# Another order of every engine's step, gates in five uneven batches, the head rsqrt on VectorE

## The chip, the cores and the metric

One core of a Trainium2 chip runs the kernel. The metric is the device time in microseconds of one execution. The five engines named here are TensorE (PE in the profile), VectorE (DVE), ScalarE (ACT), GpSimd (POOL) and SyncE (SP, which only issues DMAs here). Each runs its own instruction stream in order, and they wait for each other by semaphores.

## The reference

`x` and `ctx` are 128 sequences of 64 tokens of 128 numbers, in fp32. Four residual blocks follow each other, each on the layer norm `n(x)` over the last axis:

```
A: x = x + mlstm(q=n(x), k=v=ctx)      # 4 heads of 32; input and forget gates from q, ctx, ctx
       log_f = log_sigmoid(forget gate); running sum over the 64 tokens; causal decay
       D = exp(log_D - max log_D); C = (q k^T / sqrt(32)) * D
       h = C v / (max(|sum C|, exp(-max log_D)) + 1e-6); layer norm of each head, times a scale
B: x = x + fp8(clip(n(x))) W^T + bias  # each value rounded to 3 mantissa bits
C: hid = tanh(n(x) W_p^T); p = 64 * sigmoid(hid V_p^T)
       scores over the 4 tokens of ctx around p, softmax, times exp(-(s - p)^2 / 2)
       x = x + weighted sum of those tokens of ctx
D: x = x + sigmoid(xr W_r^T) * (relu(xk W_k^T)^2 W_v^T)
       xr and xk mix n(x) with the n(x) of the token before
```

## The kernel before, in words

The 8192 tokens are 64 tiles of 128 (two sequences each); four tiles make a group, so there are 16 groups (`NG`), and one instruction mostly does a group, 128 partitions by 512 columns. All of `x` and `ctx` stays in SBUF (`x_all`, `ctx_all`). SyncE loads two groups, all weights, and then more groups.

A group passes eleven stages. Stages 0 and 1 take the statistics of A's layer norm (`bn_stats` on VectorE, `rstd_a` as a power on GpSimd, `normed_a` on ScalarE). Stage 2, the *front*, transposes `normed_a` and `ctx` on TensorE, makes the gates' preactivations (`gate_cols`) and `ctx W_a` (`kw_all`). SyncE then spreads `gate_cols` with 8 small DMAs a group into `gate_rows`, so that a row holds one sequence and head. The *chain* (`chain_start`, `chain_log`, `chain_rows`) works out the log forget gates, their running sum and maximum on VectorE for four groups at a time, splits the result in three bf16 parts (`parts`), and SyncE spreads those to the groups (`group_parts`, 3 DMAs each). Stage 5 makes the scores, the decay by matmuls with `group_parts` (`decay_product`) and an Exp, and `weights`; stages 5 and 6 the heads, their sum of squares, `h_var` (L1071), `h_rstd` as two powers on GpSimd (L538, L542), `h_n`, `h_s` and the addition to `x_all`. Stage 7 is B: norm, clamp (L1079), exponent by a bit mask (L1096), `magic`, `x_q`, and the product. Stage 8 is C from the norm to `att`; stages 9 and 10 are the window's sum, the addition, and D.

The program runs 26 steps. In step i every stage with skew k works on group i - k, so up to eleven groups are in work at once. The order of the pieces within one engine's step is written by hand, as in this head of VectorE's step:

```
def step(i):
    if works(i, 8):
        g = i - 8
        dve.wait_ge(ffn_in_psum, g + 1)
        dve.tensor_tensor(x_all[:, g, :, :], ffn_ps..., ALU.add)
```

The eight PSUM banks each have a few users: bank 0 holds the transposed q, `ctx W_a` and half of the scores, bank 1 the transposed ctx, the gates and the other half, banks 2 and 3 the decay and then the heads, bank 4 B's transposes and product, bank 5 C's transposes, window scores, positions and window sum, bank 6 the hidden layer and the transposed attention, bank 7 all of D. A product into a bank waits until its last content has been read.

## Time and profile before

| | us |
|---|---|
| median of 3 runs | 528.65 (528.25 to 528.85) |
| the profiled execution | 528.52 |
| its span in the trace | 526.8 |
| TensorE busy | 387.4 |
| VectorE busy | 319.3 |
| GpSimd busy | 294.6 |
| ScalarE busy | 282.6 |
| mean granted clock of TensorE | 0.815 of 2.4 GHz |

The span runs from the first to the last instruction in the trace; the execution's time holds what lies around it. Busy is the time in which an engine had an instruction at work. The granted clock is the share of TensorE's full 2.4 GHz, on a mean over levels of 2.4 and 1.2 GHz. In the profile a line L is a line of the kernel before; `<-` behind an idle time names what ended it.

### The profile page before, as it was taken

The page shows a single profiled execution, that of the slowest core. Times are in us where ns is not written, and L with a number is a line of the kernel's source. Part 1 is how long each engine was busy: PE and PEld are TensorE (multiplying, and loading weights), DVE is VectorE, ACT ScalarE, POOL GpSimd, SP SyncE. Part 2 cuts the span into 40 slices and gives each one's busy share as a digit, 9 for nine tenths or more (in the row PEclk, how much of TensorE's full clock was granted, in tenths as well). Part 3 has the DMA queues.
Part 4 walks back from the last instruction along what each step waited for, and adds up shares of the span by engine and source line. Part 5 has one row for each costly group of instructions (what it writes and reads, how often), then busy time and mean ns, then how long its engine had stood idle before and what let it go on. Part 6 is the DMA issues. An engine that isn't in the chain of part 4 may idle for free.

```text
span 526.8 us, 12932 instructions
## 1 busy us (share of the span) xinstructions
PE 387.4 (74%) x4436; PEld 284.8 (54%) x4454; DVE 319.3 (61%) x1185; ACT 282.6 (54%) x671; POOL 294.6 (56%) x388
## 2 busy tenths in 40 slices
PE   2237359779597979886979897868987877775655
PEld 1124136547384757654857665746665655653633
DVE  1311543346966867689649577896978868736330
ACT  2215423235356776774468776537576576565530
POOL 2363100664448576775467776667787786843321
PEclk9999655565566898897598999778999989879776
DMA  4212221110101010200100000001000000000000
GB/s 114 81 41 59 66 61 41 44 41 1 45 18 39 6 44 22 61 4 12 31 4 21 4 22 23 2 12 30 22 2 22 22 2 22 21 2 21 22 20 20
DMA packets 31779, 15.12 MB, mean 29 GB/s; under 512 B 4731, under 2 KB 31714, under 8 KB 31714
## 3 DMA queue, kind: packets, MB, share of 16 engines
q1 hardware_dynamic: 31714, 14.30, 9.7%
q8 instruction: 35, 0.57, 0.4%
q14 instruction: 30, 0.25, 0.2%
HBM read 8.85 MB, written 4.19 MB: 25 GB/s over the span
## 4 chain that ended last, share of the span: by engine, by line
issue 37%; POOL 21%; PE 19%; DVE 11%; ACT 7%; SPq 3%; DMA 1%; POOLq 1%; DVEq 0%; ACTq 0%
POOL h_rstd L542 3%; POOL h_s L587 2%; POOL x_all L600 2%; PE banks L1338 2%; POOL clipped L568 2%; ACT normed_b L694 2%; PE banks L1347 2%; ACT normed_c L673 2%; POOL x_all L606 2%; PE banks L1348 2%; POOL k_act L549 2%; POOL rstd_a L497 1%; POOL rstd_d L531 1%; POOL rstd_b L511 1%; PE banks L1463 1%
## 5 line engine op out<-in xcount | busy, mean ns | idle before, releaser
L538 POOL TENSOR_TENSOR h_rstd<-h_var,half_power 128x8 f32<-128x8 f32 x16 | 27.2, 1698 | 31.9 <-DVE h_var L1071 31.9
L673 ACT ACTIVATE normed_c<-x_all,shift_c,rstd_c 128x128 f32<-128x128 f32 x64 | 26.4, 483 | 19.7 <-DVE shift_c L980 19.6
L1347 PE MATMUL banks<-w_mix,x_now 128*128 128x128 f32 x128 | 31.7, 337 | 1.6 <-ACT k_relu L715 1.6
L1338 PEld LDWEIGHTS banks<-vp_col,hid 100*128 100x128 f32 x128 | 17.1, 208 | 26.8 <-ACT hid L709 26.8
L793 ACT ACTIVATE normed_a<-x_all,shift_a,rstd_a 128x128 f32<-128x128 f32 x64 | 26.2, 489 | 8.8 <-DVE shift_a L861 8.7
L1348 PE MATMUL banks<-w_mix,x_prev 128*128 128x128 f32 x128 | 30.3, 326 | 0.0
L728 ACT ACTIVATE normed_d<-x_all,shift_d,rstd_d 128x128 f32<-128x128 f32 x64 | 26.3, 482 | 5.5 <-DVE shift_d L1089 5.5
L595 POOL TENSOR_TENSOR pg<-prob,gauss 128x256 f32<-128x256 f32 x16 | 11.6, 726 | 31.4 <-DVE prob L1187 31.4
L1338 PE MATMUL banks<-vp_col,hid 100*128 100x1 f32 x128 | 18.5, 265 | 12.8 <-ACT hid L709 12.8
L765 ACT ACTIVATE prob<-scm,neg_max 128x64 f32<-128x64 f32 x64 | 17.0, 336 | 18.5 <-DVE neg_max L1158 18.5
L1347 PEld LDWEIGHTS banks<-w_mix,x_now 128*128 128x128 f32 x128 | 24.5, 239 | 4.4 <-issue 4.4
L662 ACT COPY ctx_t<-banks 128x512 f32<-128x512 f32 x16 | 9.3, 580 | 32.8 <-PE banks L1255 32.8
L694 ACT ACTIVATE normed_b<-x_all,shift_b,scale_b 128x128 f32<-128x128 f32 x64 | 26.4, 485 | 0.7 <-DVE shift_b L1021 0.7
L542 POOL TENSOR_TENSOR h_rstd<-h_var,half_power 128x8 f32<-128x8 f32 x16 | 26.3, 1643 | 0.0
L492 POOL TENSOR_TENSOR var_eps_a<-mv_a,eps_col 128x4 f32<-128x4 f32 x16 | 3.2, 200 | 40.9 <-DVE mv_a L1004 40.8
L1255 PE MATMUL banks<-ident,ctx_all 128*128 128x128 f32 x64 | 15.4, 386 | 14.4 <-DVE v_mean L869 9.6
L600 POOL TENSOR_TENSOR x_all<-x_all,y 128x512 f32<-128x512 f32 x16 | 20.3, 1270 | 9.5 <-DVE y L1181 9.5
L999 DVE BATCH_NORM_STATS2 stats_a<-x_all 128x6 f32<-128x128 f32 x64 | 13.8, 279 | 19.1 <-DMA x_all<-in_x_dram 19.1
L1270 PE MATMUL banks<-ctx_t,w_t 128*128 128x512 f32 x32 | 25.2, 881 | 0.0
L587 POOL TENSOR_TENSOR h_s<-h_n,head_scale 128x512 f32<-128x512 f32 x16 | 25.2, 1575 | 0.0
L1348 PEld LDWEIGHTS banks<-w_mix,x_prev 128*128 128x128 f32 x128 | 24.9, 241 | 0.0
L555 POOL TENSOR_TENSOR off<-iota_half,pos_fl 128x256 f32<-128x256 f32 x16 | 9.8, 612 | 26.1 <-DVE pos_fl L1141 25.6
(206 smaller groups left out, 1243.3 us busy)
## 6 DMA issues: line engine op xcount, KB each, us to landing
x_all<-in_x_dram SPq DMA_DIRECT2D x16, 256.0 KB, 2.9
ctx_all<-in_ctx_dram SPq DMA_DIRECT2D x16, 256.0 KB, 3.3
out_dram<-x_all SPq DMA_DIRECT2D x16, 256.0 KB, 2.3
gate_rows<-gate_cols SPq DMA_DIRECT2D x128, 2.0 KB
group_parts<-parts SPq DMA_DIRECT2D x48, 20.0 KB, 1.8
w_raw<-in_L_ffn_weight_fp_dram SPq DMA_DIRECT2D x1, 64.0 KB
w_raw<-in_L_xattn_W_a_dram SPq DMA_DIRECT2D x1, 64.0 KB
w_raw<-in_L_ffn_W_r_dram SPq DMA_DIRECT2D x1, 64.0 KB
```

The lines of the kernel that those rows point to most:

```text
L538: pool.tensor_tensor(h_rstd[:, 0:8], h_var[:, 0:8], half_power[:, 0:8], ALU.pow).then_inc(h_rstd_ready, 1)
L542: pool.tensor_tensor(h_rstd[:, 8:16], h_var[:, 8:16], half_power[:, 8:16], ALU.pow).then_inc(h_rstd_ready, 1)
L587: pool.tensor_tensor(h_s[:, :, :], h_n[:, :, :].rearrange("p (j h) d -> p j (h d)", h=NH), head_scale[:, :].unsqueeze(1).to_broadcast([P, ...
L600: pool.tensor_tensor(x_all[:, g, :, :], x_all[:, g, :, :], y[:, :].rearrange("p (j d) -> p j d", j=TPG), ALU.add)\
L673: act.activation(normed[C_][:, j, :], x_all[:, g, j, :], ACT.Identity, bias=shift[C_][:, j:j + 1], scale=rstd[C_][:, j:j + 1]).then_inc(no ...
L694: act.activation(normed[B_][:, j, :], x_all[:, g, j, :], ACT.Identity, bias=shift[B_][:, j:j + 1], scale=scale_b[:, j:j + 1]).then_inc(nor ...
L728: act.activation(normed[D_][:, j, :], x_all[:, g, j, :], ACT.Identity, bias=shift[D_][:, j:j + 1], scale=rstd[D_][:, j:j + 1]).then_inc(no ...
L793: act.activation(normed_a[g % 2][:, j, :], x_all[:, g, j, :], ACT.Identity, bias=shift_a[g % 2][:, j:j + 1], scale=rstd_a[g % 2][:, j:j + ...
L1270: pe.matmul(bank_q[:, :], w_t[:, WA, :], ctx_t[g % RING][:, :], start=True, stop=True).then_inc(kw_in_psum, 1)
L1338: last = pe.matmul(z_ps[:, j:j + 1], hid[:, P * j:P * j + P], vp_col[:, :], start=True, stop=True)
L1347: pe.matmul(bank[7][:, tokens], x_now[:, tokens], w_mix[:, 0, :], start=True, stop=False)
L1348: last = pe.matmul(bank[7][:, tokens], x_prev[:, 2 * j:2 * j + 2, :], w_mix[:, 1, :], start=False, stop=True)
```

## The change

Every operation becomes a function, called with `works(i, skew)` from a step in which the order of the calls is new on each of the engines. The skews now are 22 to 37 for the computing engines (with the loads at 0, the stores at 84) over a loop of 100 steps, of which 22 to 52 hold work for them. The fronts follow a table `FRONT`, the gate chains a table `CHAIN` of 2, 3, 4, 4 and 3 groups, each chain working only on the partitions of its groups. On TensorE `wait_read_out` takes the waits for a bank from a record of what last read it.

Operations that differ:

- `h_rstd` is worked out on VectorE from an integer seed with two refinement steps (eight operations of 16 columns), and a factor of 0.375 is left to `head_scale`.
- the floor of the head sums: ScalarE takes their Abs, and VectorE one maximum.
- B's rounding: `magic` comes from an Abs on ScalarE and a tensor_scalar on GpSimd, in place of the bit mask and a product on VectorE; the clamp goes to GpSimd.
- C: `off` is gone, ScalarE squares `dist` with a bias; `att` is gone, the division by the softmax's sum is in the addition, four operations of 128 columns.
- C's transposes and positions move from bank 5 to bank 6.

```diff
+    FRONT = [0, 0, 1, 1, 2, 3, 4, 5, 6, 7, 8, 9, 10, 11, 12, 13]
+    CHAIN = [0, 2, 5, 9, 12]
+    CHAIN_GROUPS = [[0, 1], [2, 3, 4], [5, 6, 7, 8], [9, 10, 11, 12], [13, 14, 15]]
+    STEPS = 100
 # SyncE
             def step(i):
+                if works(i, 84):
+                    store(i - 84)
+                for c in chains(i, 14):
+                    spread_parts(c)
+                for g in fronts(i, 0):
+                    load(g)
                 if i == 0:
-                    load(0)
-                    load(1)
                     load_weights()
-                    load(2)
-                    load(3)
-                for g in front_groups(i):
+                for g in fronts(i, 11):
                     spread_gates(g)
-                    if g + SG < NG:
-                        load(g + SG)
-                if chain_of(i) is not None:
-                    spread_parts(chain_of(i))
...
 # GpSimd
-                    pool.tensor_tensor(h_rstd[:, 0:8], h_var[:, 0:8], half_power[:, 0:8], ALU.pow).then_inc(h_rstd_ready, 1)
...
-                    pool.tensor_tensor(h_rstd[:, 8:16], h_var[:, 8:16], half_power[:, 8:16], ALU.pow).then_inc(h_rstd_ready, 1)
...
-                    pool.tensor_tensor(off[:, :, :], iota_half_group, pos_fl[:, :].unsqueeze(2).to_broadcast([P, TPG, S]), ALU.subtract)\
...
+            def b_clamp(g):
...
+                pool.tensor_scalar(clipped[:, :], normed[B_][:, :, :].rearrange("p j d -> p (j d)"), FP8_MAX, -FP8_MAX, ALU.min, ALU.max)\
...
+            def b_magic(g):
...
+                pool.tensor_scalar(magic[:, :], b_abs_x[:, :], FP8_MAX * ROUND_E4M3, 1.5 * E4M3_MIN_NORMAL * ROUND_E4M3, ALU.min, ALU.max)\
...
 # ScalarE
+                act.activation(abs_sum[:, :].rearrange("p (k c) -> p k c", k=2), sums, ACT.Abs).then_inc(abs_sum_ready, 1)
...
+                act.activation(b_abs_x[:, :], normed[B_][:, :, :].rearrange("p j d -> p (j d)"), ACT.Abs, scale=ROUND_E4M3).then_inc(b_abs_ready, 1)
...
 # VectorE
+            def h_newton(g):
+
+                dve.wait_ge(h_var_ready, g + 1)
+                dve.tensor_scalar(h_seed[:, :].bitcast(I32), h_var[:, :].bitcast(I32), -0.5, RSQRT_SEED, ALU.mult, ALU.add)\
+                    .then_inc(newton_step, 1)
+                dve.wait_ge(newton_step, 8 * g + 1)
+                dve.tensor_tensor(h_square[:, :], h_seed[:, :], h_seed[:, :], ALU.mult).then_inc(newton_step, 1)
...
+                dve.scalar_tensor_tensor(out=h_rstd[:, :], in0=h_slope[:, :], scalar=1.5, in1=h_near[:, :], op0=ALU.add, op1=ALU.mult)\
+                    .then_inc(newton_step, 1)
...
+                for j in range(TPG):
+                    dve.scalar_tensor_tensor(out=x_all[:, g, j, :], in0=bank[5][:, P * j:P * j + P], scalar=rden[:, j:j + 1],
+                                             in1=x_all[:, g, j, :], op0=ALU.mult, op1=ALU.add).then_inc(stage_c_done, 1)
```

The order of the calls in a step, with their skews (a chain or a front by its table):

```
TensorE  q_transposes 25, receptance 37, ctx_transposes 25, positions 33, value 37, window_sum 35,
         key_weights 26, decay_0 28, decay_1 28, x4_transposes 36, window_scores 33, c_transposes 32,
         x_q_transposes 30, scores_01 28, scores_23 28, att_transposes 34, key 36, ffn 30,
         gates_transpose 26, heads_0 28, heads_1 28, gate_products 25, hidden 32
VectorE  v_mean_copy 27, c_max 34, c_stats 32, chain_split 28, h_norm 29, d_shift 36, h_spread 29,
         c_ends 34, h_newton 29, c_shift 32, h_apply 29, b_add 31, chain_abs 27, d_gate 37, c_add 35,
         a_shift 23, b_round 30, a_stats 22, chain_z 27, c_pos 33, c_sum 34, chain_log 27, b_stats 29,
         d_mix 36, d_stats 35, weigh_1 28, weigh_0 28, chain_max 27, b_shift 29, c_edges 33
ScalarE  chain_exp 27, z_tanh 33, chain_floor 28, ctx_copy 25, kw_copy 26, decay_exp_0 28, decay_exp_1 28,
         d_copies 36, c_copy 32, x_q_copy 30, c_outside 33, a_norm 24, att_copy 34, c_gauss 33,
         k_relu_copy 36, b_norm 29, head_sums 28, head_squares 28, c_prob 33, gates_copy 25,
         hid_tanh 32, b_abs 29, r_tanh_copy 36, q_copy 24, d_norm 35, c_norm 31
GpSimd   h_scale 29, a_add 29, c_dist 33, v_center 28, d_add 37, b_rstd 29, d_rstd 35, d_square 36,
         a_rstd 22, b_clamp 29, c_rstd 31, c_weigh 33, b_magic 29, b_shifted 29
```

## Rows read from the trace of the kernel before

**Rows 1.** Page, parts 1 and 4: busy us by engine; chain by engine.

```profile
PE 387.4 (74%) x4436; PEld 284.8 (54%) x4454; DVE 319.3 (61%) x1185; ACT 282.6 (54%) x671; POOL 294.6 (56%) x388
...
issue 37%; POOL 21%; PE 19%; DVE 11%; ACT 7%; SPq 3%; DMA 1%; POOLq 1%; DVEq 0%; ACTq 0%
```

**Rows 2.** Windows by step: busy of PE, PEld, DVE, ACT, POOL; clock, DMA.

```profile
81.60:99.90 18.30, 15.10 (x174) 10.39 (x173) 5.17 (x20) 5.46 (x12) 7.92 (x7) 0.50 0.21 60
...
170.79:195.78 24.99, 22.25 (x301) 17.00 (x299) 17.77 (x68) 17.91 (x44) 16.35 (x20) 0.92 0.09 27
...
300.70:324.40 23.70, 20.38 (x285) 15.48 (x282) 17.56 (x61) 17.30 (x42) 16.54 (x18) 0.93 0.05 14
...
324.39:350.58 26.19, 18.38 (x222) 14.60 (x220) 24.22 (x81) 12.88 (x32) 16.07 (x18) 0.84 0.04 12
...
350.58:372.35 21.77, 19.92 (x248) 15.67 (x249) 16.61 (x60) 14.32 (x36) 16.52 (x18) 0.80 0.10 25
...
393.10:413.93 20.83, 16.43 (x260) 12.52 (x256) 16.77 (x60) 13.90 (x34) 16.54 (x18) 1.00 0.05 15
...
475.00:494.60 19.60, 13.83 (x108) 10.59 (x109) 9.05 (x36) 10.11 (x25) 6.59 (x9) 0.83 0.05 15
...
494.60:509.30 14.70, 8.14 (x62) 5.86 (x62) 6.54 (x19) 5.81 (x14) 4.17 (x5) 0.88 0.06 18
...
509.30:522.00 12.70, 7.79 (x30) 5.53 (x30) 1.42 (x2) 2.85 (x5) 2.30 (x2) 0.60 0.07 21
```

**Rows 3.** Timeline of the SyncE queue, start: start us, duration us, instruction.

```profile
23.49 5.55 SPq L379 DMA_DIRECT2D gate_rows<-gate_cols  x8
...
37.51 5.37 SPq L379 DMA_DIRECT2D gate_rows<-gate_cols  x8
...
70.09 7.58 SPq L390 DMA_DIRECT2D group_parts<-parts  x12
```

**Rows 4.** Timeline of TensorE: the first two decay products.

```profile
77.83 0.64 PE L1241 MATMUL banks<-row_cols,group_parts 96*64 96x512 bf16 x2 [0.47 <-issue]
...
96.12 0.64 PE L1241 MATMUL banks<-row_cols,group_parts 96*64 96x512 bf16 x2 [1.84 <-DVE h_n L1132]
```

**Rows 5.** Groups of instructions on VectorE by form: busy us, mean ns.

```profile
L1079 DVE TENSOR_SCALAR clipped<-normed_b 128x512 f32<-128x512 f32 x16 | 6.8, 427 | 9.3 <-ACT normed_b L694 9.3
...
L1214 DVE TENSOR_TENSOR att<-pg,rden 128x256 f32<-128x256 f32 x16 | 16.4, 1024 | 0.5 <-POOL pg L595 0.5
...
L1071 DVE SCALAR_TENSOR_TENSOR h_var<-h_ss,norm_q 128x16 f32<-128x16 f32 x16 | 2.8, 176 | 1.5
...
L838 DVE TENSOR_SCALAR w_mix<-banks,one_less_mu 128x128 f32<-128x128 f32 x1 | 0.4, 351 | 0.0
...
L992 DVE TENSOR_TENSOR x_all<-banks,x_all 128x512 f32<-128x512 f32 x16 | 10.8, 675 | 11.2 <-PE banks L1299 11.0
```

**Rows 6.** Groups by form on GpSimd.

```profile
L538 POOL TENSOR_TENSOR h_rstd<-h_var,half_power 128x8 f32<-128x8 f32 x16 | 27.2, 1698 | 31.9 <-DVE h_var L1071 31.9
...
L568 POOL TENSOR_TENSOR clipped<-clipped,magic 128x512 f32<-128x512 f32 x16 | 20.3, 1269 | 0.0
...
L555 POOL TENSOR_TENSOR off<-iota_half,pos_fl 128x256 f32<-128x256 f32 x16 | 9.8, 612 | 26.1 <-DVE pos_fl L1141 25.6
...
L458 POOL TENSOR_SCALAR iota_half<-iota 128x64 f32<-128x64 f32 x1 | 0.4, 389 | 0.1
```

**Rows 7.** Groups by form on ScalarE.

```profile
L777 ACT COPY x_q_t<-banks 128x512 bf16<-128x512 bf16 x16 | 9.4, 585 | 17.3 <-PE banks L1410 17.2
...
L793 ACT ACT_TABLE_LOAD x1 | 1.3, 1283 | 6.7 <-DVE shift_a L861 6.7
```

**Rows 8.** Source lines 1172 and 1164: ns minimum/median/maximum.

```profile
L1172 DVE TENSOR_SCALAR edge<-pos_fl x16: 159/1229/1236, 143.9 to 494.5; 128x4 f32<-128x4 f32 x16
...
L1164 DVE TENSOR_TENSOR x_q<-clipped,magic x16: 680/1477/1519, 114.4 to 474.3; 128x512 bf16<-128x512 f32 x16
```

**Rows 9.** Window of the group loads at the start.

```profile
15.00:17.00 2.00, 0.00 (x0) 0.00 (x0) 1.79 (x11) 0.00 (x0) 0.00 (x0) 1.00 0.99 293
```

More of the change, by code:

```diff
@@ L411, in _ @@
-            steps(step)
+            for i in range(STEPS):
+                step(i)
             sp.wait_ge(stored, 16 * NG)
@@ L457, in make_constants @@
                                allow_small_or_imprecise_dtypes=True))
-                then(pool.tensor_scalar(iota_half[:, :], iota[:, :], 0.5, None, ALU.add))
                 for quad in range(3):
@@ L610, in _ @@
+            for i in range(STEPS):
+                step(i)
         @block.scalar
@@ L811, in _ @@
+            for i in range(STEPS):
+                step(i)
         @block.vector
@@ new lines, in x4_transposes, with key @@
+            def x4_transposes(g):
+                wait_read_out(7)
+                pe.wait_ge(normed_ready[D_], TPG * g + TPG)
+                for j in range(TPG):
+                    last = pe.transpose(bank[7][:, P * j:P * j + P], normed[D_][:, j, :], ident[:, :])
+                last.then_inc(x4_in_psum, 1)
+                read_out[7] = ((x_k_ready, g + 1),)
+            def key(g):
+                wait_read_out(7)
+                pe.matmul(bank[7], w_t[:, WK, :], x_k[:, :], start=True, stop=True).then_inc(k_in_psum, 1)
+                read_out[7] = ((k_relu_ready, g + 1),)
@@ L1476 @@
+            for i in range(STEPS):
+                step(i)
 _INS = ['x', 'ctx_1024', 'L0_xattn_igate_kernel', 'L0_xattn_igate_bias', 'L0_xattn_fgate_kernel',
```

1840 lines of the change are left out of this document (951 added, 889 removed).

## The prediction

> **What bounds the kernel now.** I read first the page's busy shares and its chain of waits. No engine is full: TensorE works 387 of 526.8 us, the others 283 to 319, and 37% of the chain is "issue", time in which no engine's work was the cause [rows 1]. A kernel that no engine fills is bound by how its in-order queues wait for each other. So I cut the trace into its own steps, from one `y` (the last VectorE operation of a group) to the next, and looked at each engine's busy time in them [rows 2]. The reader should see four kinds of step. While the pipeline fills, a step is 18.3 us and TensorE is busy for 15.1 of it, but at a granted clock of 0.50, so its 2.4 GHz work is about half of that. A step with everything in it, the front of a new group too, is 23.7 us with TensorE at 20.4 (clock 0.93), VectorE 17.6, ScalarE 17.3, GpSimd 16.5: TensorE idles 3.3 us in it. The same step without a front is 20.8 us with TensorE at 16.4: 4.4 us idle. And in the drain a step with stages 8 to 10 alone is 19.6 us with TensorE busy for 13.8 and VectorE for 9.1: there nothing is full and the step is one long dependency chain, mainly stage 8, in which one group goes from `normed_c` to `att` through every engine within one step. A step with a gate chain is 26.2 us, the next 21.8; VectorE's busy time is 24.2 against 16.6, so a chain costs VectorE 7.6 us and the step 4.4 [rows 2]. Then I read the start: SyncE issues the 8 spreads of a group in some 5.5 us, for group 0 from 23.5 and for group 1 from 37.5, and `group_parts` from 70.1 [rows 3]; the first decay product runs at 77.8, the next one 18.3 us later [rows 4].
>
> **The change, part by part.**
>
> *Engine work.* TensorE keeps its matmuls: about 20 us in a full step. VectorE loses the clamp and the two passes for `magic` (3 x 0.43), `att` (1.02) and two of the floor operations (2 x 0.16 by the 16-column row): 2.6 us. It gains the eight operations of `h_newton` (8 x 0.176 = 1.4) and `c_add` in four parts of 128 columns from PSUM in place of one of 512: the nearest row is 0.351 for 128 columns from PSUM, so 4 x 0.35 - 0.68 = 0.7 at most; a quarter of 0.68 each would be nothing. Net -0.5 (bounds -1.2 and -0.5) [rows 5]. GpSimd loses both `h_rstd` powers (2 x 1.70) and `off` (0.61), and gains `b_clamp` and `b_magic`, tensor_scalar on 512 columns, which the trace does not show. Bounds: the one tensor_scalar on GpSimd took 0.39 for 64 columns, so 0.39 from below and 8 x 0.39 = 3.1 from above; I take 1.2, by the 512-column additions at 1.27: the width is the same. GpSimd goes from 16.5 to 14.9 (13.3 to 18.7 with the bounds) [rows 2, 6]. ScalarE gains `b_abs` (0.59 as the 512-column copy) and `head_sums` (at most that): 17.3 to about 18.0 [rows 2, 7]. So engine sums move little; TensorE stays the fullest.
>
> ScalarE's Abs is new. The trace has one table load, 1.28 us, for Copy, Identity, Exp, Square, Tanh and Relu [rows 7], so they share a table; no row has Abs. The Trainium skill (ScalarE: Activation LUTs, Table sets: the hidden batching unit) says that abs is a filler in every set, by which it costs no load.
>
> *The chain h_var to h_n.* Now it waits for 3.4 us of powers on GpSimd; then 1.4 us of busy time and small gaps, which I put at 0.3 in all, on VectorE: 1.7 us shorter. While the pipeline fills, decay product g+1 waits for `h_n` of g. But both halves of the scores now stand behind both decay products, where heads 0 and 1 stood ahead of them; at the low clock they take about 1.6 us. So I leave a fill step at 18.3.
>
> *The order.* Stage 8 (`normed_c` to `att`) was in one step; now its pieces lie at skews 31 to 35, and D's two products at 36 and 37. I walked a full step by its orders, with the durations of the trace and TensorE as the clock. Decays begin 6.7 us into TensorE's step; `h_apply` (after c_max, c_stats, h_norm, h_spread, h_newton) is done at 3.5. `x4_transposes` stands at 8.6, `d_gate` is done at 5.5. Copies, `d_mix` and `d_stats` end at 13.1, `weigh_1` and `weigh_0` at 14.4, and `gates_transpose` and the heads, which need them, begin at 15.5. VectorE's step needs some 19 us, ScalarE's is short of its limit by a microsecond, and TensorE's own 19.7 us end the step. No engine waits long, and what is late next is `c_norm`, last in ScalarE's step, at 6.7 of the next, still before `c_transposes` at 10. I add 1.8 us for what the walk leaves out and take 21.5 for a full step (23.7 now) and 18.5 for one without front (20.8 now) [rows 2].
>
> *The price of that walk* is VectorE against GpSimd. The 4-column `edge` takes 0.16 us at least and 1.23 in the median, `x_q` 0.68 and 1.48 [rows 8]: something holds them about as long as one GpSimd operation takes. The eight small operations of `h_newton` are as exposed as `edge`; I priced them free and have one hit of 1.1 us inside my 1.8. The Trainium skill (SBUF — State Buffer, Who interferes with whom) says the pair of ports that VectorE and GpSimd share is an exclusive lock, held for the whole instruction; the trace agrees with 1.23 against 0.16 us. This speaks against the change.
>
> *Gates in five batches.* The first batch needs two groups, not four. SyncE now issues ten loads ahead of the first spread: eight groups of 0.52 MB, behind the weights, take 14 us at the 293 GB/s of [rows 9], and hide behind the gates. Gates of group 0: between 23.5 and the 37.5 of the second now; I take 33, because a_norm of groups 2 and 3 and GpSimd's constants now stand ahead. `spread_parts(0)` still stands behind the spreads of five groups: 33 + 5 x 5.5 = 60.5, and two DMAs and a landing, 4: the first decay product at 64.5 (bounds 55 and 77.8) [rows 3, 4]. A batch costs the same whatever its rows: 7.6 us of VectorE, five times in place of four, in two neighbouring steps. And for batches 1 to 3 the parts are issued in the step whose decay products need them, behind a spread of 5.5 us. I charge 5 us each, by the 4.4 of now.
>
> *More steps.* From the first decay product to the last there are 25 steps (28 to 52) where 21 stood (5 to 25), but with the last group's work spread thinner.
>
> **The sum.** Start 64.5. Steps 28 to 31: 4 x 18.3 + one chain 5 = 78.2. Steps 32 to 36, one stage more in each, 20.5 on average (between the 18.3 of a fill step and the 25.0 of a nearly full one now), and two chains: 112.5. Steps 37 to 39: 3 x 21.5 + 5 = 69.5. Steps 40 to 43: 4 x 18.5 = 74. Steps 44 to 51 have no heads: three at 14.7 and five at 12.7, the two last rows of [rows 2], as bank 7's chain x4, key, receptance, value, `y` is all that is left: 107.6. From the last `y` to the end 526.8 - 522.0 = 4.8. In all 511.1 of span, against 526.8: 3.0% less. The profiled execution took 528.52 with a span of 526.8, and the median is 528.65, so 1.8 is added: 512.9; I say 512.
>
> **The rivals.**
>
> *A, faster still: the clock.* The granted clock is 0.50 in the fill and 0.92 from 171 us on [rows 2]. If the denser order has it at the high level from step 28, four steps lose 4 us (TensorE's 15.1 would be 7.6, and the rest of the chain stays) and five lose 2.5: 28 us less, 484. Against it: fill steps have the same wait for `h_n`.
>
> *B, no change: the depth eats the gain.* If each of the eight drain steps keeps a long chain, 14.7 in all and not 12.7 in five, 10 us come back, and 5 more if the first decay starts at 70: 527, about what it was. For it: the drain steps now, 19.6 with little in them [rows 2].
>
> *C, slower: VectorE's step becomes the bound through held operations.* Place: `h_newton`, `c_shift`, `h_apply` in VectorE's step, beside `b_magic` and `b_shifted` on GpSimd, on the path to the next decay product. Price: two or three holds of 1.07 (1.23 - 0.16) in the eight operations and 1.9 more for each tensor_scalar if it is at 3.1. It decides from 1.0 us a group: 16 x 1.0 = 16 us is the whole gain. With 2.2 us: 512 + 35 = 547.
>
> *D, the change doesn't do what it says*: Abs loads a table. Two Abs a group, a load at 1.28 before and behind each: 4 x 1.28 x 16 = 82 us, 594 at worst; by the skill's page it does not occur.
>
> **How the numbers follow.** My forecast (499 to 525) 0.50, A 0.19, B 0.12, C 0.17, D 0.02. The predicted time is 512. What a measurement of this kernel can tell from no change is 0.2%, 1.1 us. Faster by over 0.2% are the forecast, A and a third of B: 0.73; within 0.2% a third of B, 0.05 with the edge of C; slower 0.22. The range 488 to 537 leaves out the better half of A and the worse part of C and D, two in ten; the forecast's own is 499 to 525.
>
> **What would show it.** First decay product near 64 us. Full steps of 21 to 22 us with TensorE busy for 19 or more; front-less ones below 19.5. `h_newton` 1.7 us long where GpSimd rests; if its members' means exceed 0.4 us, C is at work. GpSimd's tensor_scalar at 1.2. One table load. Eight drain steps near 13 us. The prediction is wrong if full steps stay at 23 us or more (C, or a wait that my walk missed), if a chain step costs over 10 us, or if `gate_rows` issues come after 50 us for group 1.

## The result, and the profile after

The kernel after takes 478.5 us (median of four runs, 477.4 to 483.8) against 528.5 (528.0 to 528.9): a ratio of 0.9075, 95% interval 0.9006 to 0.9143. I had predicted 512 with a range of 488 to 537, so the sign was right and the size was not: 50 us came off where I had 16. In all that follows a ratio leaves out slow runs, in which the granted clock is lower at the same work; where it and a median differ (new_order_old_ops, warm_fill, deeper), the ratio times 528.5 decides, and since the profiles of newton_on_pool, warm_fill and deeper are of such runs, their step lengths are given with the clock.

The profiled execution took 477.7 us with a span of 475.6. The page, parts 1 and 4, against [rows 1]:

```profile
PE 366.5 (77%) x4454; PEld 271.6 (57%) x4454; DVE 322.8 (68%) x1288; ACT 289.9 (61%) x705; POOL 249.3 (52%) x372
...
POOL 34%; issue 31%; PE 16%; SPq 7%; DVE 5%; DMA 3%; ACT 2%; POOLq 1%; DVEq 0%; ACTq 0%
```

The busy sums say little: VectorE is 3.5 us fuller, GpSimd 45 emptier. TensorE, with the same matmuls (some records are missing from the trace of before), is busy 21 us less. The work is the same; its granted clock is higher (mean 0.851 here, 0.815 before).

Windows by step, columns as in [rows 2]. Up to the fifth line a step runs from one first decay Exp to the next, in the drain from one `y` to the next. The lines are steps 28 and 30 of the fill, a full step (37), one with a chain and without front (39), one without either (41), and four of the drain.

```profile
68.87:84.72 15.85, 13.65 (x172) 9.70 (x171) 6.07 (x27) 5.45 (x13) 2.12 (x2) 0.61 0.01 2
107.31:125.00 17.69, 16.34 (x187) 11.87 (x186) 7.35 (x20) 8.16 (x18) 4.94 (x8) 0.58 0.02 6
248.84:267.21 18.37, 18.37 (x279) 14.29 (x278) 15.15 (x61) 17.07 (x44) 13.24 (x17) 1.00 0.05 11
286.76:311.87 25.11, 18.14 (x248) 13.61 (x246) 23.94 (x86) 14.57 (x38) 12.61 (x17) 0.83 0.06 16
330.94:348.05 17.11, 16.05 (x252) 12.79 (x251) 15.81 (x64) 14.32 (x35) 13.39 (x18) 1.00 0.06 18
415.81:426.36 10.55, 9.23 (x94) 7.11 (x96) 6.73 (x27) 9.76 (x26) 4.83 (x6) 1.00 0.10 26
436.18:446.01 9.83, 6.55 (x64) 4.94 (x66) 5.22 (x17) 4.64 (x11) 3.50 (x4) 1.00 0.10 28
446.01:458.52 12.51, 8.59 (x46) 6.11 (x46) 3.88 (x16) 4.37 (x10) 3.52 (x4) 0.73 0.07 21
458.52:470.82 12.30, 7.64 (x30) 5.99 (x30) 1.43 (x2) 3.12 (x6) 2.30 (x2) 0.70 0.08 23
```

Three things are to be seen. In the full step TensorE is busy for all of 18.37 us: TensorE waits for nothing. In the step without front it idles 1.06 us; most of it (0.88) is the wait for `h_n`. And the two steps at 9.83 and 12.51 have the same loop of stage D; what differs most is the clock, 1.00 and 0.73.

The SyncE queue at the start, against [rows 3], and TensorE's first two decay products, against [rows 4]:

```profile
32.86 11.52 SPq L366 DMA_DIRECT2D gate_rows<-gate_cols  x16
...
58.50 5.38 SPq L366 DMA_DIRECT2D gate_rows<-gate_cols  x8
63.92 3.75 SPq L376 DMA_DIRECT2D group_parts<-parts  x6
```

```profile
67.14 0.59 PE L1488 MATMUL banks<-causal,ident_bf 128*128 128x512 bf16 x1 [9.47 <-DMA group_parts<-parts]
...
83.52 0.39 PE L1488 MATMUL banks<-causal,ident_bf 128*128 128x512 bf16 x1 [0.81 <-DVE h_n L1160]
```

Groups by form on VectorE, GpSimd and ScalarE, against [rows 5 to 8]; busy us, then mean ns of one:

```profile
L1145 DVE TENSOR_TENSOR h_square<-h_near 128x16 f32<-128x16 f32 x16 | 12.8, 802 | 0.5
L1135 DVE TENSOR_TENSOR h_square<-h_seed 128x16 f32<-128x16 f32 x16 | 8.3, 521 | 0.5
L1137 DVE TENSOR_TENSOR h_excess<-h_square,h_var 128x16 f32<-128x16 f32 x16 | 5.8, 362 | 0.6
L1142 DVE SCALAR_TENSOR_TENSOR h_near<-h_bend,h_seed 128x16 f32<-128x16 f32 x16 | 2.8, 175 | 0.5
L1277 DVE SCALAR_TENSOR_TENSOR x_all<-banks,rden,x_all 128x128 f32<-128x128 f32 x64 | 17.9, 342 | 2.1 <-PE banks L1604 2.1
L1190 DVE TENSOR_TENSOR x_q<-clipped,magic 128x512 bf16<-128x512 f32 x16 | 15.9, 993 | 0.0
L1243 DVE TENSOR_SCALAR edge<-pos_fl 128x4 f32<-128x4 f32 x16 | 2.7, 172 | 0.6
L548 POOL TENSOR_SCALAR clipped<-normed_b 128x512 f32<-128x512 f32 x16 | 10.3, 645 | 16.8 <-ACT normed_b L743 16.4
L556 POOL TENSOR_SCALAR magic<-b_abs_x 128x512 f32<-128x512 f32 x16 | 10.1, 631 | 15.0 <-ACT b_abs_x L751 14.0
L751 ACT ACTIVATE b_abs_x<-normed_b 128x512 f32<-128x512 f32 x16 | 10.0, 625 | 0.0
L657 ACT ACT_TABLE_LOAD x1 | 1.3, 1283 | 16.7 <-DVE shift_a L989 16.7
```

The eight operations of `h_newton` sum to 2.8 us a group (the means of all eight), not the 1.4 that I priced: the other 1.4 are holds, by which I mean that an operation of VectorE lasts until the GpSimd operation beside it ends. Other holds went: `edge` has a mean of 0.17 us for 0.83 before, `x_q` 0.99 for 1.19. There is one table load, so Abs costs none.

The way from `h_var` to `h_n`, in a step without front of before and then of after:

```profile
404.23 0.17 DVE L1071 SCALAR_TENSOR_TENSOR h_var<-h_ss,norm_q 128x16 f32<-128x16 f32 x1
407.75 0.69 DVE L1132 TENSOR_TENSOR h_n<-banks,h_rstd 128x512 f32<-128x512 f32 x1 [0.19 <-POOL h_rstd L542]
```

```profile
342.53 0.17 DVE L1126 SCALAR_TENSOR_TENSOR h_var<-h_ss,norm_q 128x16 f32<-128x16 f32 x1
346.22 0.69 DVE L1160 TENSOR_TENSOR h_n<-banks,h_rstd 128x512 f32<-128x512 f32 x1
```

From the end of the one to the start of the other it is 3.4 us before and 3.5 after: the new operations alone make this way no shorter. The mean over the 16 groups falls all the same, from 4.8 to 3.1 us. In nine groups of before (`h_n` from 135 to 342 us) `h_apply` stood behind other work of VectorE and began 0.8 to 4.7 us after the powers were done.

### The profile page after: what moved, and what is told of

The parts are those of the page before. It is cut to its first block, busy times and chain, and to the rows that moved or that the text cites. A ratio compares the mean times of both kernels' runs of the same rounds, so it can differ in the third digit from the quotient of the medians.

```text
span 475.6 us, 13080 instructions
## 1 busy us (share of the span) xinstructions
PE 366.5 (77%) x4454; PEld 271.6 (57%) x4454; DVE 322.8 (68%) x1288; ACT 289.9 (61%) x705; POOL 249.3 (52%) x372
## 3 DMA queue, kind: packets, MB, share of 16 engines
q1 hardware_dynamic: 31714, 14.30, 11.5%
## 4 chain that ended last, share of the span: by engine, by line
POOL 34%; issue 31%; PE 16%; SPq 7%; DVE 5%; DMA 3%; ACT 2%; POOLq 1%; DVEq 0%; ACTq 0%
SPq L366 6%; POOL k_act L587 3%; POOL clipped L563 3%; POOL x_all L541 3%; POOL h_s L534 3%; POOL x_all L593 2%; PE banks L1463 2%; POOL rstd_b L483 2%; PE banks L1515 2%; POOL pg L580 2%; POOL v_aug L522 2%; POOL rstd_c L502 2%; PE banks L1524 2%; POOL rstd_d L514 2%; POOL magic L556 2%
## 5 line engine op out<-in xcount | busy, mean ns | idle before, releaser
L743 ACT ACTIVATE normed_b<-x_all,shift_b,scale_b 128x128 f32<-128x128 f32 x64 | 26.3, 482 | 19.4 <-DVE shift_b L1182 19.4
L1488 PE MATMUL banks<-causal,ident_bf 128*128 128x512 bf16 x32 | 13.9, 434 | 31.0 <-DMA group_parts<-parts 20.0
L471 POOL TENSOR_TENSOR rstd_a<-var_eps_a,half_power 128x4 f32<-128x4 f32 x16 | 16.3, 1019 | 39.9 <-ACT normed_a L657 39.0
L534 POOL TENSOR_TENSOR h_s<-h_n,head_scale 128x512 f32<-128x512 f32 x16 | 20.8, 1297 | 28.1 <-DVE h_n L1160 28.1
L1463 PE MATMUL banks<-q_t,ctx_t 32*64 32x64 f32 x1024 | 34.4, 252 | 0.0
L766 ACT ACTIVATE normed_c<-x_all,shift_c,rstd_c 128x128 f32<-128x128 f32 x64 | 26.3, 483 | 12.9 <-DVE shift_c L1217 12.9
L1463 PEld LDWEIGHTS banks<-q_t,ctx_t 32*64 32x64 f32 x1024 | 31.9, 159 | 2.5 <-issue 1.6
L1418 PE MATMUL banks<-ident,normed_a 128*128 128x128 f32 x64 | 15.3, 385 | 21.4 <-ACT normed_a L657 19.8
L1620 PE MATMUL banks<-x_k,w_t 128*128 128x512 f32 x32 | 19.9, 707 | 14.8 <-DVE x_k L1304 14.8
L1096 DVE SCALAR_TENSOR_TENSOR weights<-banks,decay 128x512 f32<-128x512 f32 x16 | 10.7, 668 | 30.3 <-PE banks L1463 30.3
L593 POOL TENSOR_TENSOR x_all<-x_all,y 128x512 f32<-128x512 f32 x16 | 20.3, 1268 | 16.6 <-DVE y L1313 16.6
L1418 PEld LDWEIGHTS banks<-ident,normed_a 128*128 128x128 f32 x64 | 10.9, 199 | 29.9 <-issue 27.6
L1313 DVE SCALAR_TENSOR_TENSOR y<-r_tanh,banks 128x512 f32<-128x512 f32 x16 | 10.9, 682 | 22.4 <-PE banks L1639 22.4
L1515 PE MATMUL banks<-v_aug,weights 64*64 64x33 f32 x512 | 23.7, 254 | 0.0
```

The costliest lines, as they stand in the source:

```text
L534: pool.tensor_tensor(h_s[:, :, :], h_n[:, :, :].rearrange("p (j h) d -> p j (h d)", h=NH), head_scale[:, :].unsqueeze(1).to_broadcast([P, ...
L593: pool.tensor_tensor(x_all[:, g, :, :], x_all[:, g, :, :], y[:, :].rearrange("p (j d) -> p j d", j=TPG), ALU.add)\
L743: act.activation(normed[B_][:, j, :], x_all[:, g, j, :], ACT.Identity, bias=shift[B_][:, j:j + 1], scale=scale_b[:, j:j + 1]).then_inc(nor ...
L766: act.activation(normed[C_][:, j, :], x_all[:, g, j, :], ACT.Identity, bias=shift[C_][:, j:j + 1], scale=rstd[C_][:, j:j + 1]).then_inc(no ...
L1418: last = pe.transpose(bank_q[:, P * j:P * j + P], normed_a[g % 2][:, j, :], ident[:, :])
L1463: last = pe.matmul(score_ps[h % 2][half, h // 2, j, :], ctx_t[g % RING][head, tokens], q_t[g % RING][head, tokens], start=True, stop=True)
```

## The experiments

Each is compared with the kernel before, measured beside it; its distance to the kernel after is taken to 478.5. The profiles show the mechanism, the medians and ratios the size. Left-out lines of a diff are marked by three dots.

### The parts of the change, put back one at a time

**Powers on GpSimd.** The head rsqrt becomes two powers of 8 columns again, at the head of GpSimd's step.

```diff
+            def h_power(g):
...
+                pool.tensor_tensor(h_rstd[:, 0:8], h_var[:, 0:8], half_power[:, 0:8], ALU.pow).then_inc(newton_step, 1)
+                pool.tensor_tensor(h_rstd[:, 8:16], h_var[:, 8:16], half_power[:, 8:16], ALU.pow).then_inc(newton_step, 1)
...
+                if works(i, 29):
+                    h_power(i - 29)
...
-                if works(i, 29):
-                    h_newton(i - 29)
```

> After, with the head rsqrt put back as two powers on GpSimd, at the head of its step. Theory 1 (the way from h_var to h_n sets only the steps in which TensorE waits for h_n; it is 3.4 us of powers against 2.8 us of held small operations, so 0.6 to 1 us longer a group): 478.5 plus 10 to 16, 488 to 495. Rival 1 (GpSimd, 3.4 us fuller in a step, becomes late): plus 2 us or more a group, over 510. Rival 2 (the eight held operations cost as much as the powers): within 2 us of 478.5.

Measured 527.2 us, ratio 0.996 (0.992 to 1.000): the whole gain is gone, and rival 1 holds. GpSimd's timeline and VectorE's in a step without front show why:

```profile
379.03 0.73 POOL L588 TENSOR_TENSOR pg<-prob,gauss 128x256 f32<-128x256 f32 x1 [1.42 <-DVE prob L1243]
379.85 0.61 POOL L564 TENSOR_SCALAR magic<-b_abs_x 128x512 f32<-128x512 f32 x1
380.61 1.26 POOL L571 TENSOR_TENSOR clipped<-clipped,magic 128x512 f32<-128x512 f32 x1
381.83 1.65 POOL L532 TENSOR_TENSOR h_rstd<-h_var,half_power 128x8 f32<-128x8 f32 x1
383.44 1.64 POOL L533 TENSOR_TENSOR h_rstd<-h_var,half_power 128x8 f32<-128x8 f32 x1
```

```profile
378.69 0.17 DVE L1135 SCALAR_TENSOR_TENSOR h_var<-h_ss,norm_q 128x16 f32<-128x16 f32 x1
...
385.12 0.69 DVE L1143 TENSOR_TENSOR h_n<-banks,h_rstd 128x512 f32<-128x512 f32 x1 [6.08 <-POOL h_rstd L533]
```

`h_n` comes 6.3 us behind `h_var` (3.5 in after): 3.3 of powers, 3.0 of work queued ahead of them. I had counted the powers and not the queue in front of them. TensorE's waits for `h_n` are 49.1 us in all where after has 11.0, by the list of its waits:

```profile
PE banks L1469 <- DVE h_n L1143: 49.1, 14, 6.2
```

**The powers in a better place**, ahead of `c_weigh`:

```diff
+                if works(i, 28):
+                    h_power(i - 28)
                 if works(i, 33):
                     c_weigh(i - 33)
```

> After with the head rsqrt as two powers on GpSimd, but ahead of c_weigh, magic and the magic sum in GpSimd's step, where in the run before this one they stood behind these. There h_n came 6.3 us behind h_var, 3.3 of it powers and 2.9 the work queued ahead of them; in after it is 3.5 us. Theory 2 (all time on the loop counts): h_n 3.5 to 4.2 us behind h_var, so within 0.7 us a group of after, 478 to 492. Rival (the 3.3 us of GpSimd's time cost by themselves, or the work pushed back is late in its turn): 505 or more.

Measured 500.7 us, 0.949 (0.943 to 0.956), between the two. `h_n` stands 3.4 us behind `h_var`, as in after, and still it costs 22 us: `pg`, `magic` and the sum of `clipped` and `magic` stand behind 3.3 us of powers, `x_q` now waits for the sum (2.8 us in all) and is held longer (1.40 us for 0.99). A step without front is 19.54 us for 17.11. That the work behind the powers makes the loss is read from this trace; no run separates it.

**Clamp and magic on VectorE**, behind the next `h_apply`, without the Abs (`b_clamp` here is the clamp and the exponent mask):

```diff
+                if works(i, 30):
+                    b_clamp(i - 30)
                 if works(i, 31):
                     b_add(i - 31)
+                if works(i, 30):
+                    b_magic(i - 30)
```

> After, with clamp, exponent mask and magic put back on VectorE behind h_apply of the next step, and no Abs on ScalarE. VectorE gets 1.3 us more a group, GpSimd 1.24 less, ScalarE 0.6 less. Theory 1 (TensorE ends a full step, VectorE is not the bound): plus 0 to 0.5 us a group, 478 to 487. Rival (VectorE is the bound and every microsecond on it counts): 16 x 1.3 = 21 more, 499.

Measured 496.2 us, 0.940 (0.935 to 0.945), 17.7 above after: the rival, nearly. VectorE's work in a step without front is 17.2 us of 19.5 (15.8 of 17.1 in after), and `x_q` and `pos`, which follow, run beside GpSimd's sum and are held for 1.65 and 1.23 us. VectorE still idles 2.3 us of the step (1.7 for `abs_sum`), and the clock in it is 0.91 for 1.00: that VectorE is what ends the step is not shown.

**Both put back**, in the new order (the powers in the better place):

> The order, the five batches and the pipeline of after, with both moved pieces put back: the head rsqrt as two powers on GpSimd in the better place (this alone took 500.7), clamp and magic on VectorE (this alone 496.2), each against 478.5. Theory A (the two lie on one loop and add up): 478.5 + 22.2 + 17.7 = 518.4, 512 to 524, so the order alone is worth some 10 of the 50 us. Theory B (they lie on loops beside each other, the longer one sets the step): 500 to 506, the order alone is worth 22 to 28.

Median 511.0 us (504.3 to 512.9), ratio 0.961 (0.951 to 0.972), which is 508 us. It lies between the theories: the two losses of 22 and 18 us make about 30, so they overlap in part. The other two corners, in the old order, follow below.

**Four batches of four groups**: `CHAIN = [0, 4, 8, 12]`.

> After, with four gate batches of four groups in place of 2, 3, 4, 4, 3. The first decay product waits for the gates of group 3: the spreads of group 3 end at 57.4 in after, a chain took 12 us from the landing to the parts, so parts at 70 in place of 64 and the first decay product at 72 to 73 (67.1 in after), plus 5.5. One chain fewer in the fill: minus 3.5 to 5. Theory 1: 476 to 484, no clear difference. Rival (the small first batch is what made the gain at the start): first decay product at 78 or later and 490 or more.

Measured 488.7 us, 0.923 (0.917 to 0.930), 10 more than after; I had expected no difference. The first decay Exp starts 7.4 us later (76.3 for 68.9). By the last step with heads one chain fewer has given back 5 of it (383.8 for 381.7), but its drain took 93.5 us for 89.2: in that execution (484.4 us) its first step and its last three had clocks of 0.67 to 0.85. So how much of the 10 us is of the batches and how much of the clock is open.

### The operations of after in the order of before

> The order and the four batches of before, with the operations of after (head rsqrt as eight steps on VectorE, clamp and magic on GpSimd, Abs on ScalarE). Putting the powers back into after took the whole gain back, so the rsqrt must be worth much more than the 0.6 to 1 us a group of theory 1. Theory 2 (the loop from h_n through the next decay product and heads to the next h_n sets the step, and everything on it counts in full, in either order): 16 x 1.5 to 2.8 us off 528, 483 to 504. Theory 3 (the powers hurt in after only because of the place that I gave them in GpSimd's queue, and the order brought the gain): 512 to 528.

These are the head rsqrt on VectorE, clamp and magic on GpSimd and the Abs of B's rounding on ScalarE (`b_abs_x` lies in the space of `w_raw`, as this order leaves no room in SBUF for another tile of 512 columns). Measured 568.6 us, 1.078 (1.073 to 1.084): 40 slower than before, outside both theories. A step without front is 24.0 us for 20.8. `x_q` waits 15.9 us in all for GpSimd's sum, for which it did not wait before, and TensorE, whose waits for `x_q` were 18.9 us in before, has

```profile
PE banks L1431 <- DVE x_q L1185: 46.9, 15, 6.9
```

Next with the head rsqrt alone: its eight operations stand where `h_apply` stood, the powers are gone, nothing else is changed:

> Before with one edit: the head rsqrt as eight steps on VectorE, in the place where h_apply stood. With clamp, magic and Abs moved too it took 568.6. There h_newton stood behind pos on VectorE, which waits for tanh_z, and ran free of holds (8 x 0.17). Theory (in before the wait of h_apply for the powers had passed under that of pos for tanh_z, and the loop is that of stage C within one step; GpSimd is relieved of 3.3 us): 520 to 530. Rival (the newton steps by themselves made the 40 us of loss): 550 or more. Rival 2 (time from h_var to h_n counts here as in after): 505 or less.

Measured 552.3 us, 1.046 (1.036 to 1.056). In before a step is one chain through stage C; `pos_fl`, which GpSimd's `off` waits for, stood 1.3 us behind `pos_gt`; here it is 2.7, and a step without front grew from 20.8 to 22.1; the eight operations sum to 1.5 us, so hardly anything holds them. TensorE's waits for `x_q` are 29.4 us. Moving `pos_fl` ahead should have healed it:

```diff
+                if works(i, 8):
...
+                    dve.tensor_tensor(pos_fl[:, :], pos_r[:, :], pos_gt[:, :], ALU.subtract).then_inc(pos_fl_ready, 1)
                 if works(i, 6):
...
+                    h_newton(g)
...
-                if works(i, 8):
...
-                    dve.tensor_tensor(pos_fl[:, :], pos_r[:, :], pos_gt[:, :], ALU.subtract).then_inc(pos_fl_ready, 1)
```

> Before with the head rsqrt on VectorE, its eight operations and h_apply behind pos_fl, in place of ahead of it (that took 552.3). Theory (in the order of before a step is stage C's chain tanh_z, pos, pos_fl, off, ..., x_q, and the powers on GpSimd ran beside it; the 2.3 us of newton and h_apply stood on it 16 times): off starts 1.7 to 2.3 us earlier, 16 times: 552 minus 27 to 37, 515 to 525. Rival (the loss is of GpSimd's or VectorE's load and not of the place): 545 or more. A result between means that another wait takes its place: h_n later is late for the next decay product.

Measured 558.1 us, 1.058 (1.049 to 1.066): worse, and my theory fell. A step without front is 23.9 us, at a clock of 0.79 where the run before has 0.92. The means of two of the eight operations, in old_order_newton and then in old_order_newton_later:

```profile
L954 DVE SCALAR_TENSOR_TENSOR h_bend<-h_excess 128x16 f32<-128x16 f32 x16 | 2.8, 175 | 0.6
L957 DVE SCALAR_TENSOR_TENSOR h_near<-h_bend,h_seed 128x16 f32<-128x16 f32 x16 | 2.8, 175 | 0.5
```

```profile
L954 DVE SCALAR_TENSOR_TENSOR h_bend<-h_excess 128x16 f32<-128x16 f32 x16 | 17.1, 1069 | 0.6
L957 DVE SCALAR_TENSOR_TENSOR h_near<-h_bend,h_seed 128x16 f32<-128x16 f32 x16 | 13.1, 821 | 0.5
```

An early `pos_fl` starts `off`, `dist` and the sum on GpSimd just when VectorE does its small operations: the eight go from 1.5 to 3.7 us, and `h_n` is late for the next decay product (TensorE waits 1.66 us for it). The same eight operations cost 1.5, 2.8 or 3.7 us by what GpSimd does beside them.

So the four corners are: old order and old operations 528.5, old order and new operations 568.6, new order and old operations 508, both new 478.5. "Operations" are here the head rsqrt and B's rounding alone. All the rest of the change is counted with the order: the five batches, the banks, the Abs for the floor of the head sums, `off` and `att` folded away. So the order with all that goes with it is worth 20 us, these operations alone cost 40, together they give 50.

### The waits that were named

**Scratch of the head rsqrt in PSUM**, and squares written as two products:

```diff
-        h_var = sb("h_var", [P, 16])
...
+        h_var, h_square, h_bend, h_slope = [bank[3][:, 288 + 16 * k:304 + 16 * k] for k in range(4)]
...
-                dve.tensor_tensor(h_square[:, :], h_seed[:, :], h_seed[:, :], ALU.mult).then_inc(newton_step, 1)
+                dve.tensor_tensor(h_square[:, :], h_seed[:, :], h_var[:, :], ALU.mult).then_inc(newton_step, 1)
...
-                dve.tensor_tensor(h_excess[:, :], h_square[:, :], h_var[:, :], ALU.mult).then_inc(newton_step, 1)
+                dve.tensor_tensor(h_excess[:, :], h_square[:, :], h_seed[:, :], ALU.mult).then_inc(newton_step, 1)
```

> After with four of the scratch tiles of the head rsqrt in free columns of bank 3, and each square written as two products with the third factor, so that only one of the eight operations has all its operands in SBUF. In after three operations end where a GpSimd operation on 256 or 512 columns ends: 0.68, 0.47 and 1.18 us in place of 0.17. Theory 2 (they are held by GpSimd's work on SBUF, and time on the loop counts in full while TensorE waits for h_n): the sum of the eight falls from 2.8 to about 1.7 us; steps without front 1.0 us shorter (TensorE idles only that long in them), fill steps about 1 us shorter, full steps the same: 478.5 minus 6 to 12, 466 to 473. Rival (the holding is not of SBUF operands, PSUM tiles are held as well or are slower): within 2 us of 478.5 or above.

Measured 470.3 us, 0.893 (0.887 to 0.899): as expected. By form, and a window of a step without front:

```profile
L1136 DVE SCALAR_TENSOR_TENSOR banks<-h_excess 128x16 f32<-128x16 f32 x16 | 6.5, 403 | 0.6
L1142 DVE TENSOR_TENSOR banks<-h_near,banks 128x16 f32<-128x16 f32 x16 | 2.9, 179 | 0.5
```

```profile
318.00:333.90 15.90, 15.90 (x257) 12.73 (x253) 14.49 (x63) 14.18 (x37) 13.33 (x18) 1.00 0.07 19
```

The eight sum to 1.64 us; the only one whose inputs both lie in SBUF (`h_excess` twice) is the only one still held. TensorE is now busy for all 15.90 us of the step, so the limit has passed to it. The holds cost 8 us in all, 0.5 a group and not 1.4: in after TensorE waited for `h_n` in 9 steps only, 11.0 us in all, and not in the full steps 37 and 38. The Trainium skill (SBUF — State Buffer, Who interferes with whom) says that a VectorE instruction with two SBUF inputs contends with a GpSimd instruction that reads SBUF, and one with at most one, outside the two-port modes, does not: the rows agree. The one-input `h_seed` was not free of it in SBUF either: in after it took 0.47 us in the three groups in which it met GpSimd's `magic` (97.8, 120.2 and 137.5 us) and 0.17 in the other thirteen.

**Parts issued one SyncE step earlier:**

```diff
-                for c in chains(i, 14):
+                for c in chains(i, 13):
                     spread_parts(c)
```

> After, with spread_parts of a batch one of SyncE's steps earlier, ahead of the load and the spread of gates that stood before it. Theory (the parts of batch 0 were ready at 56.7 and were issued at 63.9, those of batches 1 to 3 behind 5.4 us of spreads while TensorE waited 9.5, 3.5, 3.5 and 3.5 us for them): first decay product 6 us earlier, and 2 to 3.5 us for each of three batches: minus 8 to 15, 463 to 471. Rival 1 (only the first moves, later batches wait for the chain and not for the queue): minus 6, 472. Rival 2 (the gates of later groups come later and take it back): no change.

Measured 460.0 us, 0.871 (0.865 to 0.878): 18.5 less than after, more than I expected. SyncE's timeline:

```profile
45.88 10.74 SPq L366 DMA_DIRECT2D gate_rows<-gate_cols  x16
56.67 3.75 SPq L376 DMA_DIRECT2D group_parts<-parts  x6
...
87.83 5.66 SPq L376 DMA_DIRECT2D group_parts<-parts  x9
```

The parts of batch 0 go at 56.7 and not 63.9, those of batch 1 at 87.8 and not 102.4; TensorE's 20.0 us of waits for `group_parts` are gone from its list (its waits for `h_n` are 17.6 us for 11.0), and the first decay Exp starts at 61.8 for 68.9. The line in after was:

```profile
PE banks L1488 <- DMA group_parts<-parts: 20.0, 4, 9.5
```

A step of the fill that holds a chain falls from 22.6 to 18.4: of the 7 us that a chain seemed to cost, 4 were SyncE's queue.

**Other banks for the drain**: receptance of groups 8 to 15 in bank 1, value in bank 0.

```diff
+        def v_bank(g):
+            return 0 if g >= 8 else 7
+        def r_bank(g):
+            return 1 if g >= 8 else 7
```

> After, with receptance of groups 8 to 15 written to bank 1 and value to bank 0, which the last scores have left. Theory (a step of the drain is the loop of bank 7 through x4, x_k, key, k_relu, receptance, r_tanh, value, y): the loop loses y and the receptance pair, 1.5 to 2.2 us of 9.8 a step, eight steps: minus 10 to 16, 462 to 468. Rival 1 (the drain's steps are set by stages B and C or by the queues): no change in the steps with C, only the last three shorter, minus 5. Rival 2 (no effect): 478.

Measured 474.5 us, 0.898 (0.891 to 0.906), 4 less: rival 1. Steps with stage C in them are as before (12.1, 11.3, 10.4, 10.4 for 12.3, 11.3, 10.6, 10.6); only those with D alone shorten, the last four 8.9 to 10.0 for 9.8 to 12.5. At an equal clock of 1.00 the edit is worth 0.9 us a step (8.95 for 9.82); the last three ran at 0.82 and 0.83, where after had 1.00, 0.73 and 0.70, so the clock has a part in their lengths. In the steps with stage C ScalarE is busy for 9.8 of 10.6 us (window 415.81:426.36), and bank 7 is not what holds them. The same profile has a full step that the edit does not touch (it is step 37):

```profile
251.09:275.11 24.02, 24.02 (x279) 18.10 (x278) 15.09 (x61) 17.64 (x43) 13.11 (x17) 0.73 0.03 6
```

It has the 279 matmuls of 248.84:267.21 in after, which took 18.37 us at 1.00.

### The clock and the depth

**Idle gaps of the fill filled** with matmuls that nobody reads:

```diff
+            def warm(n):
...
+                    pe.matmul(bank[7], ident_bf[:, :], causal[:, :, :, :], start=True, stop=True)
...
+                if i in (28, 30):
+                    warm(32 if i == 28 else 20)
...
+                if 28 <= i <= 33:
+                    warm(8)
```

> After, with matmuls added whose result nobody reads: 32 and 20 of 128x512 bf16 into bank 7 ahead of the decay products of steps 28 and 30, where TensorE waits for parts, and 8 in each of steps 28 to 33 ahead of the heads, where it waits for the weighing. In after the granted clock fell from 1.00 to 0.50 when TensorE had been idle from 58 to 67 us and stood at 0.50 to 0.67 until 110. Theory (the idle gaps of the fill bring the low clock, and with it TensorE's 18 us steps): clock 0.8 or more from 68 to 110, fill steps 1 to 4 us shorter: minus 5 to 20, 458 to 473. Rival (the clock stays low, the added work only costs): plus 5 to 15.

Ratio 0.909 (0.901 to 0.918), about 480 us: no gain. The clock did rise in places (1.00 from 75 to 80 and from 100 to 110 us, where after has 0.50 to 0.67), and fell again in between (0.50 at 85 to 95). Step 28 was 15.4 us for 15.9 and step 30, all of it near the full clock, 15.3 for 17.7; steps 31 and 33 were 21.2 and 21.5 for 20.1 and 20.2. So the full clock takes up to 2.4 us off a fill step. At step 34 this execution (489.1 us) was 3.0 us ahead of after's; it lost that and more behind the fill, where nothing was added: step 34 took 22.3 us for 16.0 (clock 0.58 for 1.00), the last two 14.1 and 13.7 at clocks of 0.62 and 0.50. Why the total did not fall is not shown.

**The same in the drain**, 3 and 8 matmuls into bank 3 in steps 46 to 52:

> After with matmuls added whose result nobody reads, in steps 46 to 52: 3 of 128x512 bf16 into bank 3 ahead of value, 8 ahead of key, where TensorE waits 0.7 and 2.5 us. In after the last two steps are 12.5 and 12.3 us at clock 0.73 and 0.70, the two before them 9.8 at 1.00, with the same operations of stage D. Theory (the clock makes the difference, not the work): if the clock stays at 1.00 the last two steps fall to 10 to 10.5: minus 3 to 5, 473.5 to 475.5. Rival (the price of 12.7 was one of the work): unchanged steps at clock 1.00, or 478 to 483 by the added work. If the clock falls all the same, the run tells nothing on the step and 478 to 483 is to be expected.

Measured 479.6 us, 0.912 (0.904 to 0.919). The clock stays at 1.00 to the end; windows of 10 us:

```profile
451.00:461.00 10.00, 8.49 (x59) 5.35 (x57) 4.71 (x15) 4.54 (x11) 3.50 (x4) 1.00 0.10 28
461.00:471.00 10.00, 7.71 (x44) 4.80 (x45) 1.74 (x3) 3.15 (x6) 2.31 (x2) 1.00 0.09 26
```

The last three steps are 9.8, 9.8 and 9.6 us where after has 9.8, 12.5 and 12.3. The theory holds: a step of stage D alone is 9.8 us of work at the full clock, and 12.3 to 12.5 is the same step at 0.70 to 0.73. The 5 us gained there were lost in the steps before, where TensorE is on the path and the added matmuls cost 1 to 2 us a step (12.6, 12.7 and 10.8 for 10.6, 10.6 and 9.8), so the total did not move.

**One step deeper**: the fifteen skews of stage D plus one.

> After with the whole of stage D one step later (d_stats to d_add, 15 operations, each skew plus 1); nothing else. The pipeline is one step deeper, the work of each step the same. Theory (depth costs what a step of the drain costs at its clock, 9.8 us at 1.00 and 12.4 at 0.70): plus 9 to 13 us, 488 to 492. My prediction's price of a step was 12.7 (plus 12.7, 491). Rival (the last groups' steps only move, since a step with less in it is shorter: stage D's loop was the drain's bound and the other stages get out of its way earlier): plus 4 or less.

Ratio 0.931 (0.919 to 0.942), 492 us, 13 more, at the upper end of the theory. In its profiled execution (498.2 us) the last four steps were 12.9 to 14.1 us, at clocks of 0.50 to 0.68. A step of depth costs about a step of the drain.

### All three waits removed

> After with three edits together: parts one SyncE step earlier (alone 460.0, minus 18.5), scratch of the head rsqrt in PSUM (alone 470.3, minus 8.2), receptance and value of groups 8 to 15 in banks 1 and 0 (alone 474.5, minus 4.0). If they are separate terms: 478.5 - 30.7 = 447.8, 444 to 452. If the shorter loop of the rsqrt only lets TensorE wait for something else where parts come earlier: 453 to 460.

Measured 434.9 us (430.8 to 442.6), 0.824 (0.815 to 0.833): 43.6 less than after, more than the sum of the three (30.7). The fill steps without chain are 14.1 to 15.9 us, but for one of 20.3 at a clock of 0.64; the clock is 0.95 on the mean from 150 us on (0.90 in all), and the last four steps take 8.9 to 10.0. It is the fastest version of this study, 18% under before.

## Why the prediction was wrong

By its own sum, term by term, against the span of the kernel after. Steps are cut at 68.87 (first decay Exp), 145.09, 248.84, 311.87, 381.65 (last `y` of a step with heads) and 470.82 (last `y`).

- **Start 64.5: measured 67.1.** The mechanism was right, SyncE's order of issue included (gates from 32.9 by my 33, parts at 63.9 by my 60.5). parts_first shows what the place behind a spread is worth. From this product to its Exp there are 1.7 us more, which my sum did not name.
- **Steps 28 to 31, 78.2: measured 76.2.** A plain step is 15.9 to 17.7, not 18.3; the other two are 22.6 and 20.1.
- **Steps 32 to 36, 112.5: measured 103.8; steps 37 to 39, 69.5: measured 63.0; steps 40 to 43, 74: measured 69.8.** 19.4 us in all: the first of the two terms that failed. My walk of a full step was right in kind: "TensorE's own 19.7 us end the step", and TensorE is busy for all of it. It was wrong in two sizes. The 19.7 stood for a clock of 0.93, that of the rows; at 1.00 it is 18.4. And of the 1.8 us that I added "for what the walk leaves out" there was nothing in step 37 and 0.9 us in step 38 (19.55 us long). A step without front is 17.1 us at 1.00, and not 18.5. Steps 32 to 36 at "20.5 on average" had one of 16.0, step 34, at a clock of 1.00. A chain cost 5.5 to 7 us and not 5, which took some of it back. That the clock makes such steps shorter is read from different executions: step 34 took 16.0 us at 1.00 here and 22.3 at 0.58 in warm_fill, step 37 took 18.4 at 1.00 here and 24.0 at 0.73 in value_bank.
- **Drain, 107.6: measured 89.2.** This is the second term that failed, 18.4 us: "three at 14.7 and five at 12.7, the two last rows of [rows 2]". The rows had what stands in them, but the last was at a granted clock of 0.60 and the one above it at 0.88. I named bank 7's chain as the load and took the length at whatever clock the row had. At 1.00 the same chain is 9.8 us (warm_drain holds it there to the end), and six of the eight steps in after are at 1.00.
- **End 4.8: measured 4.8.**

The differences add up to the 35.5 us between 511.1 and 475.6.

The parts that I costed one by one: clamp and magic at 1.2 us each are 0.64; `c_add` at 0.35 is 0.342; Abs is free of a load. `h_newton` at 1.4 is 2.8 us: I allowed one hit of 1.1 us, the holds are 1.4. I said that the way to `h_n` would be 1.7 us shorter. On the mean it is, but by luck: the operations made it no shorter in the steps without front (3.5 us for 3.4), and of the 27 us that the 16 ways lost together 22 are VectorE's queue in front of `h_apply`, which I had not seen. Then I gave the way nearly nothing in the sum, as TensorE ended the step; yet putting the powers back cost 22 to 49 us, since then `h_n` came late for TensorE in 14 steps (newton_on_pool), or on time, but with GpSimd's other work behind it (powers_earlier).

The rivals. A gave 484 and was nearest, but its cause did not occur in the steps where it was to begin: the clock stayed at 0.58 to 0.65 in steps 28 to 33, and was 1.00 in steps 34 and 35. Its price of 2.5 us a step is near what warm_fill took off step 30 (2.4), its price of 4 us for the first four is not. B's eight long drain steps did not come: stage C lies over several steps, as the change intended. C is at work by its own sign (means of 0.80 and 0.52 us among the eight, over the 0.4 that I had named), with its price mis-sized by place: 1.4 us a group in after, worth 8 us (newton_psum), because TensorE waited for `h_n` in few steps. In the old order the loss was 24 us with hardly a hold (old_order_newton) and 30 with 2.3 us of them a group (old_order_newton_later). D did not occur.

What stays open: in the old order, why the loss is 24 us in old_order_newton, where the 1.3 us a step of the steps without front make 21, and 40 in old_order_new_ops_2, where their 3.2 would make 51; other steps grew by other amounts (to 25 to 32 us), partly at a lower clock, and no run separates these. And why the three edits of the last run give 13 us more than their sum; the higher clock is there, that it is the cause was not tested. Nor was it tested which part of the change brought the higher clock from step 34 on: the clock differs between executions at the same work, too.

## What to carry to other kernels

A row's length belongs to its clock: before a step is priced by a row, read the granted clock of that row and ask which clock the new kernel will have there; here the same loop took 12.3 to 12.7 us at 0.60 to 0.73 and 9.8 at 1.00. Don't cost an operation alone: ask what stands behind it in its queue and what runs on the neighbour engine beside it, since the same eight small operations took 1.5, 2.8 or 3.7 us and the same two powers cost 22 or 49 us of kernel time by their place. And when an order and a set of operations change together, test all four corners, because each may lose without the other.
